# Windowed attention: one product per block on quarters of TensorE's array, one copy of the transposed probabilities, reordered reads in the output product

### What does this kernel compute?

```python
def _L0_conv_ref(x, wq, wk, wv, wo, bn_gamma, bn_beta, bn_mean, bn_var):
    ...
    Q = _conv1x1(xp, wq)                       # 128 -> 64 channels
    K = _conv1x1(xp, wk)
    V = _conv1x1(xp, wv)
    ...
    Qw, Kw, Vw = (to_win(Q), to_win(K), to_win(V))      # (blocks, 49, 64)
    attn = jax.nn.softmax(jnp.einsum('nqc,nkc->nqk', Qw, Kw) * scale, axis=-1)
    ow = jnp.einsum('nqk,nkc->nqc', attn, Vw)
    ...
    y = _conv1x1(ow, wo)                       # 64 -> 128 channels
    inv = bn_gamma / jnp.sqrt(bn_var + BN_EPS)
    return y * inv[None, :, None, None] + (bn_beta - bn_mean * inv)[None, :, None, None]
...
x = x + _L0_conv_ref(_gn(x), ...)
```

### Which lines change?

The attention product is written as one product per block: 49 rows of probabilities against 49 rows of values, on one of four quarters of the array (two halves of the rows by two halves of the columns). The zeros in `pt` go, and with them the second copy of the transposed probabilities. The result is written to the two banks of `ax_ps`, which the projection also uses, with two new waits on PE; `o_ps` is gone. The copy `ot` keeps each block's 49 columns together, and the output product reads them in rows of the image, in chunks of four and three rows in place of two halves.

```diff
@@ -42,6 +43,7 @@
 PROJECT_LEAD = 8
 SPLIT_LEAD = 9
 XN_LEAD = 11
+TRAIL = PROJECT_LEAD - VALUE_LEAD
 RSQRT_MAGIC = 0x5F3759DF
 RSQRT_STEPS = 3
...
@@ -89,7 +91,7 @@
         axn = [sb(f"axn{j}", [P, 2, QCOL]) for j in range(2)]
         prob = [sb(f"prob{j}", [P, PAIRS, TOK]) for j in range(2)]
         pnorm = [sb(f"pnorm{j}", [P, PAIRS, PAD]) for j in range(2)]
-        pt = [sb(f"pt{j}", [P, PAIRS, 2, TOK]) for j in range(2)]
+        pt = [sb(f"pt{j}", [P, PAIRS, TOK]) for j in range(2)]
         vt = [sb(f"vt{j}", [P, PAIRS, MID]) for j in range(2)]
         ot = [sb(f"ot{j}", [P, QCOL]) for j in range(2)]
         smax = sb("smax", [P, PAIRS])
...
@@ -126,11 +128,11 @@
         v_lo = sb("v_lo", [C, MID], F16)
         id_sb = sb("id_sb", [P, P])
         ax_ps = ps("ax_ps", [P, 2, 512])
         sc_ps = ps("sc_ps", [P, 512])
         pt_ps = ps("pt_ps", [P, 512])
         v_ps = ps("v_ps", [P, 512])
-        o_ps = ps("o_ps", [P, 512])
         y_ps = [ps(f"y_ps{j}", [P, 512]) for j in range(2)]
         w_loaded = sem("w_loaded")
...
@@ -290,8 +292,6 @@
             for t in (*pnorm, *xh, *xl):
                 nc.gpsimd.memset(t[:, :, :], 0.0).then_inc(pads_ready, 1)
-            for t in pt:
-                nc.gpsimd.memset(t[:, :, :, :], 0.0).then_inc(pads_ready, 1)
             pool.wait_ge(pads_ready, PADS)
             pool.wait_ge(xn_ready, 1)
             high_part(0)
...
@@ -589,30 +589,26 @@
                                      scale=undo[:, 0:1]).then_inc(exp_done, 1)
             def copy_probs(g, n):
                 act.wait_ge(pt_done, OCTETS * g + n + 1)
                 if n >= 2:
                     act.wait_ge(o_done, OCTETS * g + n - 1)
-                for a in range(2):
-                    rows = slice(PAD * a, PAD * a + TOK)
-                    nc.scalar.activation(pt[n % 2][rows, :, a, :],
-                                         pt_ps[rows, :].rearrange("p (b t) -> p b t", t=PAD)[:, :, 0:TOK],
-                                         ACT.Copy).then_inc(pt_copied, 1)
+                nc.scalar.activation(pt[n % 2][:, :, :],
+                                     pt_ps[:, :].rearrange("p (b t) -> p b t", t=PAD)[:, :, 0:TOK],
+                                     ACT.Copy).then_inc(pt_copied, 1)
             def copy_values(g, n):
                 act.wait_ge(v_done, OCTETS * g + n + 1)
                 if n >= 2:
                     act.wait_ge(o_done, OCTETS * g + n - 1)
-                nc.scalar.activation(vt[n % 2][0:ROWS, :, :], v_ps[0:ROWS, :].rearrange("p (b c) -> p b c", c=MID),
+                nc.scalar.activation(vt[n % 2][:, :, :], v_ps[:, :].rearrange("p (b c) -> p b c", c=MID),
                                      ACT.Copy).then_inc(v_copied, 1)
             def copy_attended(g, n):
                 act.wait_ge(o_done, OCTETS * g + n + 1)
                 if n >= 2:
                     act.wait_ge(y_done, 2 * (OCTETS * g + n - 1))
-                nc.scalar.activation(ot[n % 2][:, :].rearrange("p (i w j) -> p w i j", i=WIN, j=WIN),
-                                     o_ps[:, 0:QCOL].rearrange("p (w i j) -> p w i j", i=WIN, j=WIN),
+                nc.scalar.activation(ot[n % 2][:, :].rearrange("p (d a t) -> p a d t", d=HALF, a=2),
+                                     ax_ps[:, :, 0:HALF * TOK].rearrange("p a (d t) -> p a d t", t=TOK),
                                      ACT.Copy).then_inc(o_copied, 1)
             def step(g, k, last=False, crossing=False):
...
@@ -668,8 +664,8 @@
             def transposes(g, n):
                 pe.wait_ge(norm_done, RING * g + n + 1)
                 if n > 0:
-                    pe.wait_ge(pt_copied, 2 * (RING * g + n))
-                for d in range(PAIRS // 2):
+                    pe.wait_ge(pt_copied, RING * g + n)
+                for d in range(HALF):
                     last = nc.tensor.transpose(pt_ps[:, d * P:(d + 1) * P],
                                                pnorm[n % 2][:, 2 * d:2 * d + 2, :].rearrange("p a t -> p (a t)"),
                                                id_sb[:, :])
...
@@ -679,6 +675,9 @@
                 pe.wait_ge(xl_ready, RING * g + n + 1)
                 if n > 0:
                     pe.wait_ge(ax_copied, RING * g + n)
+                if n > TRAIL:
+                    pe.wait_ge(o_copied, RING * g + n - TRAIL)
                 j, w = tile_of(n)
                 for q in range(2):
                     last = split_product(ax_ps[:, q, 0:QCOL].rearrange("p (w t) -> p w t", t=TOK),
...
@@ -708,30 +707,34 @@
                                                 start=True, stop=True)
                 last.then_inc(sc_done, 1)
-            def attend(g, n):
-                pe.wait_ge(pt_copied, 2 * (RING * g + n + 1))
+            def attend(g, n, end):
+                pe.wait_ge(pt_copied, RING * g + n + 1)
                 pe.wait_ge(v_copied, RING * g + n + 1)
-                if n > 0:
-                    pe.wait_ge(o_copied, RING * g + n)
-                for b in range(PAIRS):
-                    d, h = b // 2, b % 2
-                    last = nc.tensor.matmul(o_ps[PAD * h:PAD * (h + 1), 2 * d * TOK:2 * (d + 1) * TOK],
-                                            vt[n % 2][0:ROWS, PAIRS // 2 * h + d, :],
-                                            pt[n % 2][0:ROWS, b, :, :].rearrange("p a t -> p (a t)"),
-                                            start=True, stop=True)
+                pe.wait_ge(ax_copied, RING * g + min(n + TRAIL + 1, end))
+                pe.nop(nofuse=True)
+                for d in range(HALF):
+                    for a in range(2):
+                        for h in range(2):
+                            rows = slice(PAD * a, PAD * a + TOK)
+                            last = nc.tensor.matmul(ax_ps[PAD * h:PAD * (h + 1), a, d * TOK:(d + 1) * TOK],
+                                                    vt[n % 2][rows, HALF * h + d, :],
+                                                    pt[n % 2][rows, 2 * d + h, :], start=True, stop=True)
                 last.then_inc(o_done, 1)
             def output(g, n):
                 pe.wait_ge(o_copied, RING * g + n + 1)
-                half = QCOL // 2
-                for c in range(2):
+                chunks = ((0, 4), (4, WIN))
+                for c, (i, e) in enumerate(chunks):
                     for h in range(2):
                         if c == 0 and n > 0:
                             pe.wait_ge(y_added, 2 * (RING * g + n - 1) + h + 1)
                         rows = slice(PAD * h, PAD * (h + 1))
-                        last = nc.tensor.matmul(y_ps[h][:, c * half:(c + 1) * half], woT[rows, :],
-                                                ot[n % 2][rows, c * half:(c + 1) * half], start=True, stop=True)
+                        last = nc.tensor.matmul(y_ps[h][:, i * QW * WIN:e * QW * WIN].rearrange(
+                                                    "p (i w j) -> p i w j", w=QW, j=WIN), woT[rows, :],
+                                                ot[n % 2][rows, :].rearrange("p (w i j) -> p i w j", i=WIN,
+                                                                             j=WIN)[:, i:e], start=True, stop=True)
                         if c == 1:
                             last.then_inc(y_done, 1)
...
@@ -749,7 +752,7 @@
                 if there(k + SCORE_LEAD, end):
                     scores(g, k + SCORE_LEAD)
                 if there(k + VALUE_LEAD, end):
-                    attend(g, k + VALUE_LEAD)
+                    attend(g, k + VALUE_LEAD, end)
                 if there(k + OUTPUT_LEAD, end):
                     output(g, k + OUTPUT_LEAD)
...
@@ -760,7 +763,7 @@
             nc.tensor.transpose(y_ps[0][:, 0:C], wo_sb[:, :, :].rearrange("p h c -> p (h c)"),
                                 id_sb[:, :]).then_inc(w_done, 1)
             pe.wait_ge(tops_ready, 1)
-            nc.tensor.transpose(o_ps[0:2, 0:P], tops[:, :], id_sb[:, :]).then_inc(tops_turned, 1)
+            nc.tensor.transpose(pt_ps[0:2, 0:P], tops[:, :], id_sb[:, :]).then_inc(tops_turned, 1)
             pe.wait_ge(powers_ready, 1)
             nc.tensor.matmul(ax_ps[:, 0, 0:2], powers[:, :], id_sb[0:2, 0:2], start=True,
                              stop=True).then_inc(scale_done, 1)
```

More of the change, by code:

```diff
@@ L16 @@
 PAD = 64
-ROWS = PAD + TOK
+HALF = 4
 GN_GROUP = 4
@@ L35 @@
 LATE = OCTETS - 3
-PADS = 4 + 2 * XN_RING
+PADS = 2 + 2 * XN_RING
 OUTPUT_LEAD = 4
@@ L487, in _ @@
             dve.wait_ge(tops_turned, 1)
-            link(nc.vector.tensor_reduce(top[:, :], o_ps[0:2, 0:P], AX.X, ALU.max))
+            link(nc.vector.tensor_reduce(top[:, :], pt_ps[0:2, 0:P], AX.X, ALU.max))
             link(nc.vector.tensor_scalar(top[:, :], top[:, :], 1.0 / AMAX_RANGE, AMAX_RANGE, ALU.max, ALU.min))
```

### Where does the old version spend its time?

How to read it: one execution, slowest core, us unless ns; L and a number is a source line. 1 busy time by engine, 2 the same in 40 slices (tenths; PEclk the granted TensorE clock), 3 DMA queues, 4 the chain that set the end, 5 groups by cost and what they waited for, 6 DMA issues and landing times.

```text
span 2648.1 us, 116950 instructions
## 1 busy us (share of the span) xinstructions
PE 2506.1 (95%) x46087; PEld 2049.7 (77%) x46087; DVE 1930.9 (73%) x4340; ACT 2267.7 (86%) x3588; POOL 1669.6 (63%) x1552
## 2 busy tenths in 40 slices
PE   0599999999999999999999999999999999999998
PEld 0488877888778887788877887878877888788887
DVE  8777777777777777777777777777777777765565
ACT  0499988999889998899988998989988999888887
POOL 2466666666566666666656666666666666666664
PEclk9999999999999999999999999999999999999999
DMA  9566656666566666666666665666666666444442
GB/s 347 215 245 251 245 228 232 246 255 254 219 247 244 248 245 230 243 246 244 248 230 235 253 255 219 255 239 247 245 231 240 248 244 246 159 165 161 162 167 98
DMA packets 110780, 611.26 MB, mean 231 GB/s; under 512 B 13088, under 2 KB 13408, under 8 KB 110688
## 3 DMA queue, kind: packets, MB, share of 16 engines
q1 hardware_dynamic: 110688, 610.42, 61.1%
HBM read 404.85 MB, written 205.52 MB: 230 GB/s over the span
## 4 chain that ended last, share of the span: by engine, by line
PE 92%; issue 5%; DVE 2%; ACT 1%; POOL 0%; SPq 0%; ACTq 0%; DMA 0%; DVEq 0%; POOLq 0%
PE y_ps L733 16%; PE sc_ps L705 16%; PE o_ps L719 15%; PE pt_ps L673 11%; PE ax_ps L664 6%; PE ax_ps L665 6%; PE ax_ps L666 6%; PE v_ps L665 4%; PE v_ps L666 4%; PE v_ps L664 4%; DVE moments L364 1%; ACT pt L598 0%; DVE stats L462 0%; DVE prob L392 0%; POOL xl L265 0%
## 5 line engine op out<-in xcount | busy, mean ns | idle before, releaser
L278 POOL TENSOR_TENSOR pnorm<-prob,rinv 128x392 f32<-128x392 f32 x512 | 432.6, 845 | 893.7 <-DVE rinv L404 893.7
L265 POOL TENSOR_TENSOR xl<-xn,xh 128x784 f16<-128x784 f32 x512 | 835.5, 1632 | 1.1 <-ACT xn L575 0.8
L385 DVE TENSOR_REDUCE smax<-sc_ps 128x8 f32<-128x392 f32 x512 | 289.7, 566 | 642.8 <-PE sc_ps L705 629.2
L415 DVE SCALAR_TENSOR_TENSOR os<-y_ps,bias,xs 128x392 f32<-128x392 f32 x1024 | 628.8, 614 | 54.2 <-PE y_ps L733 54.0
L598 ACT ACTIVATE pt<-pt_ps 49x392 f32<-49x392 f32 x1024 | 507.7, 496 | 104.0 <-PE pt_ps L673 51.1
L353 DVE BATCH_NORM_STATS2 stats<-st 128x392 f32 (+1 forms) x992 | 543.7, 558 | 5.1 <-DMA st<-x_dram 5.1
L575 ACT ACTIVATE xn<-xs,gn 128x784 f32<-128x784 f32 x435 | 482.6, 1110 | 63.7 <-issue 63.7
L705 PE MATMUL sc_ps<-axn,xn 128*49 128x49 f32 x16384 | 482.0, 211 | 12.4 <-DVE prob L392 12.4
L719 PE MATMUL o_ps<-pt,vt 113*64 113x98 f32 x8192 | 461.1, 253 | 32.3 <-issue 30.1
L733 PE MATMUL y_ps<-ot,woT 64*128 64x196 f32 x4096 | 483.7, 355 | 0.9 <-DVE os L415 0.9
L271 POOL CAST xh<-xn 128x784 f16<-128x784 f32 x512 | 438.7, 857 | 70.7 <-ACT xn L575 70.7
(11 more groups left out here) (76 smaller groups left out, 3342.6 us busy)
## 6 DMA issues: line engine op xcount, KB each, us to landing
xs<-x_dram SPq DMA_DIRECT2D x256, 784.0 KB, 5.2
out_dram<-os SPq DMA_DIRECT2D x256, 784.0 KB, 3.7
st<-x_dram SPq DMA_DIRECT2D x248, 784.0 KB, 6.7
id_sb<-ident_dram SPq DMA_DIRECT2D x1, 64.0 KB, 4.0
wo_sb<-wo_dram SPq DMA_DIRECT2D x2, 32.0 KB, 3.5
wq_sb<-wq_dram SPq DMA_DIRECT2D x1, 32.0 KB, 5.4
wk_sb<-wk_dram SPq DMA_DIRECT2D x1, 32.0 KB, 5.0
wv_sb<-wv_dram SPq DMA_DIRECT2D x1, 32.0 KB, 4.6
```

The costliest lines, as they stand in the source:

```text
L265: nc.gpsimd.tensor_tensor(xl[j][:, w, 0:TOK], xn[j][:, w, :], xh[j][:, w, 0:TOK], ALU.subtract).then_inc(xl_ready, 1)
L415: nc.vector.scalar_tensor_tensor(po, y_ps[h][:, 0:QCOL].rearrange("p (i c) -> p i c", i=WIN), bias[:, :], px, ALU.add, ALU.add).then_inc(y ...
```

### How long did it take before?

| | before |
|---|---|
| time, median of 3 | 2653.2 us |
| the profiled execution: its time, its span | 2649.92 us, 2648.1 us |
| PE busy | 2506.1 us, 95% |
| PE weight loads (PEld) busy | 2049.7 us, 77% |
| ScalarE busy | 2267.7 us, 86% |
| VectorE busy | 1930.9 us, 73% |
| GpSimd busy | 1669.6 us, 63% |
| chain that ended last | PE 92%, issue 5%, VectorE 2%, ScalarE 1% |
| the chain's largest lines | output L733 16%, scores L705 16%, attention L719 15%, transposes L673 11% |
| granted clock of TensorE | 0.992 of full speed |
| DMA queue share of 16 engines | 61.1% |

### What did the forecast say?

TensorE, busy 95%, was taken as the bound. The attention product falls from 0.80 to 0.48 us, plus 0.1 us for the shape: 0.2 us an octet, about 100 us over 512, giving 2555 us, range 2470 to 2735.

### What happened to the run time?

New time over old: 1.0693, so slower.

The changed kernel takes 2835.2 us (median of four runs, 2833.2 to 2840.8), against 2652.9 us before (median of four, one run more than at the head): a ratio of 1.0693, with a 95% interval of 1.0672 to 1.0715. It is slower by 182 us, outside the range of the prediction.

The account below looks back on a forecast made before the run.

Parts of the forecast that it names:

- ScalarE's saving: Single copy of the probabilities takes half of 1.02 us per octet off ScalarE; alone it gives nothing, TensorE being later.
- The new waits on the shared buffer: Waits on the shared buffer, claimed free: the 0.53 us attended copy finishes behind 0.86 us of output products, then transposes.
- A pass costs twice the streamed plus the weight columns: Attention product on TensorE: some 60 ns a pass on its quarter, 15 ns with four together, 0.48 us for 32.
- 0.1 us for the shape: Cost added per octet for changing the array's shape once more; the values-to-scores step takes 0.12 us start to start.
- The strongest way to the other side: Passes issue every 27 ns: 32 take 0.87 us, octet grows 0.17 us, about 2740 us; slower overall had chance 0.38.
- The reordered reads: Output product's reads of the attended copy in changed order, left at zero cost.
- The gain is 0.2 us an octet: Net saving in TensorE's attention product, shape change included; about 100 us over 512 octets.
- the sum itself: Step from 0.2 us saved per octet to about 100 us over the kernel's 512 octets.
- The products run back to back: TensorE's products were taken to follow without gaps, one octet taking 4.84 us between attention products.

### Why was the prediction wrong?

The main cause of the slowdown is the supply of TensorE's own instructions. The attention product now has 16 products an octet in place of 8, and the loop of eight octets grew from 90 to 106 passes a step, each with its weight load. Where that loop lay in the program, its code did not stay in the engine's instruction store: nine blocks of 16 KB were fetched again at every second turn, and the engine stopped for about 5 us ahead of the first product of the turn. The number that shows it: with the loop untouched and only moved 16 instructions earlier, the kernel took 2581.1 us, not 2835.2. The instruction fetches fell from 292 to 13, and all of these holes ahead of the transposes went.

Where these 254 us lie, by the two profiles (spans of 2834.8 and 2583.0 us): TensorE is idle for 312 us in the changed kernel and for 148 us after the move, so 164 us are idle time. The waits put down to issue ahead of the transposes (145 us) and ahead of the output product (25 us) are gone after the move; a few smaller waits grew. The other 88 us are busy time, 2523.0 us against 2435.1 us for nearly the same passes, and this is the clock: its mean is 0.960, against 0.993. It falls to 1.2 GHz from 2.4 behind the hole that was looked at, after TensorE had been idle for 5 us: it averages 0.77 over the 6.5 us that follow, and the four transposes there take 1.11 us in place of 0.66. So the busy time of the changed kernel is close to that of the kernel before (2506.1 us) only because two things nearly cancel: products cheaper by 71 us, and 88 us lost to the clock.

Point by point:

- *The octet (16 blocks; there are 512) is bound by TensorE, and ScalarE's saving gives nothing alone.* In keeping with the runs, but the saving alone was not run. ScalarE's busy time fell by 283 us (0.55 us an octet), and the moved kernel gains 72 us, near the 71 us by which TensorE's busy time fell.
- *The new waits on the shared buffer are free.* Right: the moved kernel has all of them, and its rows of waits show none of the projection on the attended copy. Ahead of the attention product, which has the other new wait, TensorE waits 28 us in all, against 32 us before.
- *A pass costs twice the streamed plus the weight columns, near 0.4 ns each, on its part of the array; four quarters run together, so 32 passes take 0.48 us, and 0.1 us for the shape.* Forecast 0.58 us, measured 0.61 us, down from 0.80 us; the passes and the shape change were measured only together. The rule was also borne out by a kernel in which the same 16 products went over all rows, on two halves: the rule gives (98 + 64) x 0.4 = 65 ns per pass and half, and 32 passes took 1.04 us, which is 65 ns. It did not hold for the output product in one piece: 392 streamed and 128 weight columns would be 365 ns per pass and half, and four passes took 0.92 us, which is 460 ns. The Trainium skill, "TensorEngine Tiling (Array Packing)", section "Tiling Modes", says that different tiles can load weights and multiply in parallel; the 32 passes in 0.61 us on four quarters, against 1.04 us on two halves, agree.
- *The strongest way to the other side: passes cannot start closer than 27 ns.* It did not happen: 0.61 us for 32 passes is 19 ns each, the shape change included. The direction came out as this rival had it, for another reason.
- *The reordered reads cost nothing.* A term mis-sized: the output product went from 0.86 to 0.92 us, 0.06 us an octet. It is about the same with the product in one piece of 392 columns (0.92 us in the trace), so the unequal chunks alone do not explain it. Whether it is the order of the reads was not tried alone.
- *The gain is 0.2 us an octet, about 100 us over 512.* Without the holes the octet is 4.70 us, against 4.84 us: 0.14 us, 72 us over 512, which is what the moved kernel shows (2653.5 to 2581.1).

The step that failed is the sum itself, which went from 0.2 us an octet to 100 us a kernel: it took the time of the products for the time of the octet and put the fetching of their instructions at nothing without a reason. With its code refetched the kernel had 164 us more idle time and 88 us more busy time than with the same loop moved. "The products run back to back" was read from the kernel before, where 11 fetches sufficed. The diff doubled the products of one group in a loop of some 1,440 passes and weight loads, and the page before had a row of instruction fetches by which to see that the loop had been resident. No chance was given to that.

The Trainium skill, "Runtime: NRT & Kernel Launch", section "Instruction fetch mechanics", states that TensorE's store holds 128 KiB and is refilled in 16 KiB blocks of 256 instructions, and that a taken branch whose target is not in the current window of two pages stalls the engine for a fetch. The 16 KB fetches agree, and so does the stall, at about 5 us here. The window of two pages does not: the kernel before jumps back over 1,440 passes and weight loads, which by the page's 256 to a block is an estimated 5.6 blocks, and fetches nothing from 170 to 2630 us. By the 128 KiB eight blocks would stay, and the changed loop is by the same estimate 6.6 blocks, besides its few other instructions. Here too the measurement decides: the same loop stayed resident or not by 16 instructions of placement.

Not settled: that the loop's last instructions fall into one block more than stays in the store is inferred from the two shifts, one out of the refetching and one into it; no run shows it directly. How many blocks stay, and why the refetch skips turns, no run shows.

### What carries over to other kernels?

Before splitting products inside a long loop, count the instructions of a turn, and look at the instruction rows of the DMA queues. A handful of fetches means the loop is resident, and a count that grows with the turns means that a jump back can cost microseconds and the clock behind them: some 8 us for each of the 31 refetches here. When a rewrite makes each product cheaper but the time goes up, and the new idle time is put down to "issue" at the same line at a fixed period, look for instruction fetches in the holes and test the placement before giving up the rewrite: here 16 instructions fewer ahead of the loop turned a loss of 7% into a gain of 2.8%. Fewer, larger products had the same effect here, and they shorten the loop: the output product in one piece took the kernel to 2581.4 us. Whether that holds at other places in the program was not tried.

### What did the runs show of the hardware?

- A loop of TensorE can be resident or not by its position alone. Moving it 16 instructions earlier took the fetches from 292 to 13 and the time from 2835.2 to 2581.1 us. Moving another loop of almost the same length 12 instructions later took them from 13 to 157 and the time from 2774.0 to 2861.0 us.
- A missed jump back fetched nine blocks of 16 KB in all over the turn. The engine stopped for about 5 us ahead of the first product of the turn, and the granted clock behind one such hole was 0.77 over 6.5 us. In the other kernel the holes were about 4 us.
- Four quarters of the array took float32 products of 49 columns at 19 ns a pass, two halves at 33 ns (1.04 us for 32). So the distance of two starts is not bounded by the 27 ns at which the products of the scores run.
- Fewer weight loads in the output product gave nothing by themselves. One piece of 392 columns and chunks of 224 and 168, both without holes, took 2581.4 and 2581.1 us.
